# Attention 2 in 64x64 tiles of the array, its banks shared anew, and new orders, in an eight-core transformer kernel

## The edit

Scores and contexts of attention 2 are made of products of 64x64 blocks, without the zeros beside them. For the scores, a tile's rows are one head of each pair and its columns hold the first or the last four pairs; for the contexts it is the other way round. Both batches are done in one call. The scores go to banks 4 and 6, the contexts to 5 and 7, the output to bank 5, the reciprocals to bank 0, the transposed tokens of tiles 1 to 3 to bank 2. The folded query product (a_product) is split into products of 32 output partitions. GpSimd clears only the high part of the keys' matrix. The places of most calls in the lists of all five engines are new; only some of them are shown.

```diff
+        SCORE3, CONTEXT3 = [4, 6], [5, 7]
+
+        def tokens_in(t):
+
+            return bank[2 if t else 0][:, 0:2 * P]
+
+        def of_batch(x, b):
+
+            return x.rearrange("p (k b n) -> p k b n", k=4, b=2)[:, :, b]
...
-                (rows_in, (0, 1, 3)),
-                (keys_in, (2, 6)),
-                (early_in, (4,)),
-                (weights_in, (5, 8, 9)),
-                (context_in, (7,)),
-                (head_query, (10, 13, 18, 22)),
-                (head_out, (11, 14, 20, 23)),
+                (rows_in, (0, 1, 5)),
+                (keys_in, (2, 4)),
+                (early_in, (3,)),
+                (weights_in, (7, 8, 9)),
+                (context_in, (6,)),
+                (head_query, (10, 13, 19, 23)),
+                (head_out, (11, 14, 21, 22)),
                 (late_in, (12,)),
                 (halves_in, (15,)),
                 (tables_in, (16,)),
-                (bias_in, (17,)),
-                (rope_swapped, (19,)),
-                (rope_keys, (21,)),
+                (bias_in, (18,)),
+                (rope_swapped, (17,)),
+                (rope_keys, (20,)),
                 (expert_weights, (24, 25)),
...
-                blocks = (kbd, vbd)[n // 2][:, bass.ts(n % 2, TILES // 2)]
-                g.memset(blocks.rearrange("p t k b n -> p (t k b n)").bitcast(F32), 0.0).then_inc(l_bz, 1)
+                blocks = kbd[:, bass.ts(n, TILES // 2), 0].rearrange("p t b n -> p t (b n)").bitcast(F32)
+                g.memset(blocks, 0.0).then_inc(l_bz, 1)
...
-                    half_b = slice(64 * b, 64 * b + 64)
-                    g.tensor_tensor(cT[:, p, 1, :, half_b], cf[:, b].rearrange("p (k n) -> p k n", k=8),
-                                    cT[:, p, 0, :, half_b], ALU.subtract).then_inc(l_cl, 1)
+                    pairs = slice(4 * b, 4 * b + 4)
+                    g.tensor_tensor(cT[:, p, 1, pairs], cf[:, b].rearrange("p (k n) -> p k n", k=4),
+                                    cT[:, p, 0, pairs], ALU.subtract).then_inc(l_cl, 1)
...
-                (a_values, (8, 10, 19, 20)),
-                (zero_blocks, (30, 31, 40, 49)),
-                (l_keys, (36, 32, 37)),
-                (l_values, (50, 42, 51)),
-                (l_plow(0), (54, 56, 62, 66)),
-                (l_clow(0), (60, 64, 70, 72)),
+                (a_values, (7, 10, 15, 20)),
+                (zero_blocks, (19, 27)),
+                (l_keys, (28, 26, 31)),
+                (l_values, (45, 38, 50)),
+                (l_plow(0), (52, 54, 59, 65)),
+                (l_clow(0), (57, 62, 68, 72)),
...
-                a.wait_ge(l_bz, 4)
...
-                    a.activation(PTf[:, b], bank[4][:, :], ACT.Exp, scale=1.0 / (S_L * S_K)).then_inc(l_exp, 1)
+                    a.activation(PTf[:, b], bank[SCORE3[b]][:, :], ACT.Exp, scale=1.0 / (S_L * S_K)).then_inc(l_exp, 1)
...
-                    a.activation(rb3[:, b], bank[6][:, :], ACT.Copy).then_inc(l_re, 1)
+                    a.activation(rb3[:, b], bank[0][:, :], ACT.Copy).then_inc(l_re, 1)
...
                 for c in range(2):
                     for h in range(GROUP):
-                        last = pe.matmul(bank[2][:, (c * GROUP + h) * CD:(c * GROUP + h + 1) * CD], wq_in[:, p, h, c * P:(c + 1) * P],
-                                         vsb[:, h, :], start=True, stop=True)
+                        for q in range(4):
+                            last = pe.matmul(bank[2][32 * q:32 * q + 32, (c * GROUP + h) * CD:(c * GROUP + h + 1) * CD],
+                                             wq_in[:, p, h, c * P + 32 * q:c * P + 32 * q + 32], vsb[:, h, :], start=True, stop=True)
...
                 if t:
-                    pe.wait_ge(l_te, t)
-                    pe.wait_ge(l_tl, t)
+                    pe.wait_ge(l_mx, 2 * t)
                 else:
                     pe.wait_ge(f_xe, TILES)
                 for c in range(2):
-                    last = pe.transpose(bank[0][:, c * P:(c + 1) * P], ln3.out[:, p, c * P:(c + 1) * P], idf)
+                    last = pe.transpose(tokens_in(t)[:, c * P:(c + 1) * P], ln3.out[:, p, c * P:(c + 1) * P], idf)
                 last.then_inc(l_tr, 1)
...
-            def l_scores(b):
-
-                def f(t, p):
-                    if b == 0:
-                        pe.wait_ge(l_nm, t + 1)
-                        pe.wait_ge(l_kl, 2)
-                        pe.wait_ge(l_ql, 2 * t + 2)
-                    if 2 * t + b:
-                        pe.wait_ge(l_exp, 2 * t + b)
-                    else:
-                        pe.wait_ge(ld_halves, 16)
-                        pe.wait_ge(f_h, 2 * TILES)
-                    dst = bank[4][:, :].rearrange("p (k n) -> p k n", k=8)
-                    for n, (kp, qp) in enumerate(((0, 0), (0, 1), (1, 0))):
-                        pe.matmul(dst, kbd[:, t, kp, b], qa[:, p, qp, :, 64 * b:64 * b + 64], start=(n == 0), stop=False)
-                    for k in range(PAIRS1):
-                        last = pe.matmul(bank[4][:, 64 * k:64 * k + 64], sel1[:, k, :], nm3[:, p, 64 * b:64 * b + 64],
-                                         start=False, stop=(k == PAIRS1 - 1))
+            def l_scores(t, p):
+
+                pe.wait_ge(l_nm, t + 1)
+                pe.wait_ge(l_ql, 2 * t + 2)
+                if t:
+                    pe.wait_ge(l_exp, 2 * t)
+                else:
+                    pe.wait_ge(l_kl, 2)
+                    pe.wait_ge(ld_halves, 16)
+                    pe.wait_ge(f_h, 2 * TILES)
+                    pe.wait_ge(f_he, TILES)
+                for n, (kp, qp, b) in enumerate((kp, qp, b) for kp, qp in ((0, 0), (0, 1), (1, 0)) for b in range(2)):
+                    for r in range(2):
+                        rows = slice(64 * r, 64 * r + 64)
+                        for c in range(2):
+                            pe.matmul(of_batch(bank[SCORE3[r]][64 * c:64 * c + 64], b), kbd[rows, t, kp, b, rows],
+                                      qa[rows, p, qp, 4 * c:4 * c + 4, 64 * b:64 * b + 64], start=(n == 0), stop=False)
+                for r in range(2):
+                    for k in range(4):
+                        last = pe.matmul(bank[SCORE3[r]][:, k * P:(k + 1) * P], sel1[:, r, k, :], nm3[:, p], start=False, stop=(k == 3))
                     last.then_inc(l_s, 1)
-                return f
 
             def l_sums(t, p):
 
@@ -1324,56 +1333,55 @@
                     pe.wait_ge(l_rc, t)
                 else:
                     pe.wait_ge(ld_halves, 16)
-                for n, (s, kh, pp, kl) in enumerate((s, kh, pp, kl) for s in range(2) for kh in range(2) for pp in range(2) for kl in range(4)):
-                    k = 4 * kh + kl
-                    last = pe.matmul(bank[3][32 * kl:32 * kl + 32, P:P + SEQ], cnt[:, s, k, :], PT3[:, p, pp, s, 64 * k:64 * k + 64],
-                                     start=(n < 4), stop=(n >= 28))
+                for n, (b, r, pp, k) in enumerate((b, r, pp, k) for b in range(2) for r in range(2) for pp in range(2) for k in range(4)):
+                    last = pe.matmul(bank[3][32 * k:32 * k + 32, P:P + SEQ], cnt[:, b, 4 * r + k, :],
+                                     PT3[:, p, pp, r, k * P + 64 * b:k * P + 64 * b + 64], start=(n < 4), stop=(n >= 28))
                 last.then_inc(l_sum, 1)
 
-            def l_recips(b):
-
-                def f(t, p):
-                    if b == 0:
+            def l_recips(c):
+
+                def f(t, p):
+                    if c == 0:
                         pe.wait_ge(l_rl, 2 * t + 2)
-                    if 2 * t + b:
-                        pe.wait_ge(l_re, 2 * t + b)
+                    if 2 * t + c:
+                        pe.wait_ge(l_re, 2 * t + c)
                     else:
-                        pe.wait_ge(f_he, TILES)
+                        pe.wait_ge(l_te, 1)
+                        pe.wait_ge(l_tl, 1)
                     for k in range(PAIRS1):
-                        last = pe.matmul(bank[6][:, 64 * k:64 * k + 64], selr[:, b, k, :], rr3[:, p],
+                        last = pe.matmul(bank[0][:, 64 * k:64 * k + 64], selr[:, c, k, :], rr3[:, p],
                                          start=True, stop=True)
                     last.then_inc(l_rb, 1)
                 return f
 
-            def l_weighted(b):
-
-                def f(t, p):
-                    if b == 0:
-                        pe.wait_ge(l_vl, 2)
-                    if 2 * t + b:
-                        pe.wait_ge(l_c, 2 * t + b)
-                    else:
-                        pe.wait_ge(f_h, 2 * TILES)
-                    pe.wait_ge(l_ph, 2 * t + b + 1)
-                    pe.wait_ge(l_pl, 2 * t + b + 1)
-                    for n, (vp, pp) in enumerate(((0, 0), (0, 1), (1, 0))):
-                        last = pe.matmul(bank[5][:, :], vbd[:, t, vp, b], PT3[:, p, pp, b], start=(n == 0), stop=(n == 2))
-                    last.then_inc(l_pv, 1)
-                return f
+            def l_weighted(t, p):
+
```

(148 more changed lines are left out.)

259 lines of the change are left out of this document (107 added, 152 removed).

## The computation

```python
x = x + tanh(g_xattn[0]) * attention1(layernorm(x), ctx)     # 32 heads of 8
x = x + tanh(g_ffn[0]) * ternary_ffn(layernorm(x))           # 1024 hidden
x = x + tanh(g_xattn[1]) * attention2(layernorm(x), ctx)
x = x + tanh(g_ffn[1]) * moe(layernorm(x))                   # 8 experts of 176, best 2

def attention2(hidden_q, kv_c):         # 16 heads of 128, latent 64
    q_hk = (hidden_q @ Wq.T).reshape(b, s, H, K)
    q_big = einsum('bshk,hkq->bshq', q_hk, w_kc_q)
    kv_rope = kv_c * cos[None] + rotate_half(kv_c) * sin[None]
    q_r = einsum('bshq,hqr->bhsr', q_big, W_qr)
    k_r = einsum('bld,hdr->bhlr', kv_rope, W_kr)
    attn = softmax(einsum('bhsr,bhlr->bhsl', q_r, k_r), axis=-1)
    ctx_c = einsum('bhsl,bld->bhsd', attn, kv_rope)
    ctx_lat = einsum('bhsd,hkd->bshk', ctx_c, w_kc_kv)
    return ctx_lat.reshape(b, s, H * K) @ Wo.T
```

## Baseline

| | us |
|---|---|
| device time, three runs | 158.65, 160.22, 160.49; median 160.22 |
| span of the profiled execution, slowest core (core 7) | 158.4 |
| spans of the eight cores | 154.5 to 158.4 |
| PE busy | 143.2 (90%) |
| PE weight loads (PEld) | 105.5 (67%) |
| DVE busy | 113.9 (72%) |
| ACT busy | 113.4 (72%) |
| POOL busy | 90.6 (57%) |
| chain that ended last, PE's share | 58% |

### Profiler output for the unedited kernel

One profiled execution on the slowest core, in us unless ns is written; L12 is line 12 of the kernel. 1 busy time (PEld: TensorE's weight loads), 2 busy tenths in 40 slices (PEclk: granted clock), 3 DMA queues, 4 the chain that ended last, 5 costly groups with the idle time before them and its releaser, 6 DMA issues.

```text
span 158.4 us, 4446 instructions; the slowest of 8 cores (154.5 to 158.4 us)
## 1 busy us (share of the span) xinstructions
PE 143.2 (90%) x1670; PEld 105.5 (67%) x1670; DVE 113.9 (72%) x274; ACT 113.4 (72%) x218; POOL 90.6 (57%) x167
## 2 busy tenths in 40 slices
PE   2973998998899979999999799999899999999993
PEld 0251545846645465878777557777479999999982
DVE  6595497979749939989886596946977787964341
ACT  3427699998999537867469898778649989546520
POOL 6606341683275784774464737686557386586660
PEclk9999699999999999999999999999999999999999
DMA  6799999992069993000274600000000000010000
GB/s 121 163 276 319 309 253 333 263 412 72 5 175 272 264 231 123 4 0 0 50 320 105 263 0 4 4 0 4 2 4 0 0 6 4 0 37 2 33 33 33
DMA packets 6948, 17.83 MB, mean 113 GB/s; under 512 B 2000, under 2 KB 3536, under 8 KB 6160
## 3 DMA queue, kind: packets, MB, share of 16 engines
q1 hardware_dynamic: 6928, 17.56, 37.9%
HBM read 17.00 MB, written 0.52 MB: 111 GB/s over the span
## 4 chain that ended last, share of the span: by engine, by line
PE 58%; DMA 12%; DVE 8%; ACT 7%; SPq 7%; issue 4%; POOL 2%; DVEq 0%; POOLq 0%
PE bank L1435 9%; PE bank L1480 8%; DMA arena<-in_w 6%; DMA arena<-in_Wo 6%; PE bank L1263 6%; PE bank L1376 5%; PE bank L1068 4%; PE bank L1311 3%; PE bank L1360 3%; SPq L453 3%; PE bank L1205 2%; PE bank L1232 2%; PE bank L1113 2%; PE bank L1457 1%; PE bank L1036 1%
## 5 line engine op out<-in xcount | busy, mean ns | idle before, releaser
L213 POOL TENSOR_TENSOR arena<-arena,half 128x1 f32<-128x1 f32 x16 | 10.7, 671 | 14.2 <-DVE arena L202 14.2
L1435 PE MATMUL bank<-arena,w1T 128*128 128x128 f16 x264 | 16.3, 219 | 0.0
L1480 PE MATMUL bank<-w2T,arena 128*128 128x256 f16 x132 | 15.7, 272 | 0.1
L688 POOL TENSOR_TENSOR arena<-arena 128x512 f16<-128x512 f32 (+1 forms) x12 | 12.6, 1058 | 5.3 <-ACT arena L973 5.3
L1036 PE MATMUL bank<-wA 128*128 128x512 f16 x36 | 12.7, 487 | 3.1 <-DVE wA L1546 3.1
L1435 PEld LDWEIGHTS bank<-arena,w1T 128*128 128x128 f16 x264 | 15.2, 98 | 0.1
L1632 DVE TENSOR_REDUCE arena<-bank 128x8 f32<-128x512 f32 x16 | 10.7, 687 | 5.9 <-PE bank L1113 5.9
L1480 PEld LDWEIGHTS bank<-w2T,arena 128*128 128x128 f16 x132 | 12.7, 98 | 1.8 <-POOL arena L688 0.4
L1263 PE MATMUL bank<-arena,wA 128*128 128x128 f16 x192 | 12.4, 219 | 0.7 <-DVE arena L1758 0.6
L696 POOL TENSOR_TENSOR arena<-arena 128x512 f16<-128x512 f32 x8 | 9.6, 1209 | 5.1 <-ACT arena L925 5.1
L961 ACT ACTIVATE arena<-bank,late 128x128 f32<-128x128 f32 x44 | 12.3, 386 | 0.3 <-PE bank L1435 0.3
(11 more groups left out here) (206 smaller groups left out, 385.5 us busy)
## 6 DMA issues: line engine op xcount, KB each, us to landing
arena<-in_w SPq DMA_DIRECT2D x3, 1024.0 KB, 13.0
arena<-in_Wq SPq DMA_DIRECT2D x4, 512.0 KB, 9.4
arena<-in_Wo SPq DMA_DIRECT2D x4, 512.0 KB, 11.4
arena<-in_Cq SPq DMA_DIRECT2D x4, 384.0 KB, 8.9
arena<-in_w1T SPq DMA_DIRECT2D x1, 1408.0 KB, 7.0
arena<-in_w2T SPq DMA_DIRECT2D x1, 1408.0 KB, 7.5
halves<-in_halves SPq DMA_DIRECT2D x1, 1280.0 KB, 15.3
arena<-in_Dq SPq DMA_DIRECT2D x4, 192.0 KB, 8.4
```

The costliest lines, as they stand in the source:

```text
L213: g.tensor_tensor(ln.rs[:, p, :], ln.ve[:, p, :], half[:, :], ALU.pow).then_inc(ln.rstd, 1)
L688: g.tensor_tensor(hs[:, p, 1, part], hf[:, p, part], hs[:, p, 0, part], ALU.subtract).then_inc(e_hs, 1)
L1435: last = pe.matmul(bank[HID4[(p + c) % 2]][:, (j - j0) * P:(j - j0 + 1) * P], w1T[:, wp, k, j * P:(j + 1) * P], xT4[:, p, xp, k, :], start ...
L1480: last = pe.matmul(bank[OUT4[t]][:, 0:D], hs[:, p, hp, j * P:(j + 1) * P], w2T[:, wp, j, :], start=False, stop=(j == EB - 1 and n == 2))
```

## A guess before measuring

It took attention 2 to be bound by TensorE. Tiles 3.5 us and query product 0.5 us took 160.2 down by 4.0 to 156.2; with some saving turning into waits, it said 156.8 us, in 153.5 to 160.3.

## Timing with the edit

The kernel now needs 7.0% more time.

| | before | after |
|---|---|---|
| device time, median us (range) | 159.44 (158.35 to 160.49) | 169.1 (167.95 to 170.11) |
| ratio, with its 95% interval | 1 | 1.070 (1.062 to 1.079) |
| profiled execution: span of the slowest core | 158.4 | 166.1 (its own device time 167.95) |
| PE, PE weight loads busy | 143.2, 105.5 | 143.2, 104.5 |
| DVE, ACT, POOL busy | 113.9, 113.4, 90.6 | 119.4, 114.5, 95.8 |

The kernel became 7% slower. VectorE runs as many instructions as before (274) and is busy 5.5 us longer; GpSimd runs two fewer (165) and is busy 5.2 us longer.

A forecast was written before the change was run, and what follows sets the result against it.

The forecast's parts named there:

- That attention 2 is bound by TensorE, and that faster products reach the end: Attention 2: TensorE busy 5.00 of 5 us from 95 to 100 us; savings in its chain of matmul groups mostly reach the end.
- The saving of the tiles, 3.5 us,: Scores and contexts of attention 2: 5.3 us saved if all four quadrants overlap, 2.2 us at 44 ns a product; 3.5 taken.
- The folded query product, from 2.00 to 1.4 us a call: Float32 query product split into 64 small ones, perhaps 1.4 us; three or four calls near the path counted as 0.5 us.
- The new orders counted as even: Call lists: possibly filling the gap at 85 to 90 us was set against an added wait; no net gain or loss.
- one gap of TensorE, at 85 to 90 us: TensorE busy 3.67 of 5 us there; the new orders may fill the idle time, with no size given for the gain.
- one wait that the joined batches add: Attention 2: both batches' scores wait for the later half of the queries, exponentials queue behind them; no size given.
- its way to the slow side: Attention 2: small tiles overlap only in part and exponential-to-context latency is exposed, about 0.6 us a tile, giving 161.5 us.

## Afterwards

### Why the prediction was wrong

It forecast 156.8 us, in 153.5 to 160.3; the new kernel takes 169.1, 7% more than before. The main cause is the rearrangement around the tiles, above all the new lists, in which each engine works off its calls. Between the end of the ternary network and the end of the experts TensorE now waits 10.2 us instead of 2.3 (cores at full clock), and with the old products put back into the new kernel it still waits 9.4. Everything but the tiles costs about 13 us together, and the tiles gave back 3.0. Of the 13, the share of the lists alone was parted from that of the joined calls and new banks only for the stretch before attention 2.

- **That attention 2 is bound by TensorE, and that faster products reach the end.** This held. With the 128x128 products of the scores and contexts put back into the new kernel it took 172.5 us, ratio 1.089 (1.084 to 1.094) to the kernel before, where the new kernel has 1.070 (1.062 to 1.079).
- **The saving of the tiles, 3.5 us,** bounded by 44 ns a product on one side and by full overlap on the other. About right: a call of 24 products takes 0.79 us instead of 1.32 for six products of 128x128, 33 ns each, which over eight calls is 4.2 us of TensorE. 3.0 us of it reached the end by the ratios, and 3.2 us, of 82.4, in the stretch from the end of the ternary network to the end of the experts on cores at full clock. The Trainium skill, TensorEngine Tiling (Array Packing), section Key Properties, says that different tiles can load weights and multiply in parallel; the trace agrees, with 0.79 us where six times 256 columns at the old rate are 0.66 and 24 times, one behind the other, would be 2.64.
- **The folded query product, from 2.00 to 1.4 us a call.** It takes 1.51, so the price was about right. What reached the end, counted as 0.5 us, was not measured.
- **The new orders counted as even.** This is the step that failed. The prediction weighed one gap of TensorE, at 85 to 90 us, that new lists might fill, against one wait that the joined batches add. It priced neither, and of the other engines it named only the exponentials behind that wait and GpSimd's clearing, while the diff gave most calls of five engines a new place. What the runs showed in its place is a loss of about 13 us for all that was rearranged. With the old code, tiles and banks under the new lists the stretch up to the end of the ternary network took 66.0 to 70.0 us instead of 61.9 to 63.6; that run took 179.5 us in all, though a part of its loss behind that stretch comes from calls that had to be split: on its slowest core TensorE waited 1.6 and 1.9 us for the first batch's banks, instead of 0.3 and 0.4. The tail of the prediction was of the same kind: its way to the slow side was small tiles and a bare latency, at 161.5 us, and no rival spoke of the lists.
- **What in the lists costs it, as far as shown.** First, VectorE and GpSimd hold each other: in the new kernel VectorE's four long instructions for the experts' low weights (1.5 to 2.2 us) run beside GpSimd's short ones for normalisation and routing, and GpSimd's subtractions (1.09 us) beside two short ones of VectorE. With the long four cut to 64 columns (which leaves the low parts out of the result), the new kernel fell from a ratio of 1.070 to 1.033, 6.0 us, and the kernel before did not move (0.998, with 0.994 to 1.002). Between the end of the ternary network and the end of the experts, on cores at full clock, the cut gave 3.4 of the 5.8 us lost there. Routing instructions of 0.21 and 0.25 us had been taking up to 1.44. Second, in the stretch before attention 2 a call stands in front of one that TensorE needs: GpSimd waited 2.2 us for the transposed context with the next normalisation behind it. That this wait costs what the stretch lost was not shown: moving it away put other calls in front of TensorE's, that stretch grew by 3.3 us, and the kernel took 171.0 us. Third, TensorE's clock, which the prediction left out. In one execution, the cores whose granted clock stayed at full speed needed 79.1 to 79.2 us from the end of the ternary network to the end of the experts, and those where it fell 80.5 to 82.1, with the same waits of TensorE, 9.9 to 10.2 us. So the clock adds about 1.3 to 3 us on five of the eight cores. Stages of core 3 of the new kernel, then of core 7 (busy us of TensorE, weight loads, VectorE, ScalarE and GpSimd, granted clock, DMA share, GB/s):

```profile
85.00:90.00 5.00, 4.84 (x119) 4.24 (x120) 4.21 (x6) 4.14 (x7) 3.65 (x3) 1.00 0.01 3
135.00:140.00 5.00, 5.00 (x77) 4.82 (x75) 4.30 (x13) 3.19 (x10) 2.38 (x5) 1.00 0.01 3
```

```profile
85.00:90.00 5.00, 3.15 (x35) 2.62 (x31) 4.41 (x6) 3.72 (x8) 3.05 (x2) 0.77 0.03 10
135.00:140.00 5.00, 4.03 (x35) 3.76 (x36) 2.27 (x7) 3.56 (x11) 4.48 (x8) 0.66 0.01 3
```

Core 7's 0.77 and 0.66 are a mixture of 2.4 and 1.2 GHz: by the microsecond, the clock is at 0.50 from 88 to 91 and from 136 to 138 us. TensorE had been busy only 1.14 of the 3 us up to 88, and 0.03 of the 2 up to 136. That such waits bring the fall is not shown. Core 3 had the like of them, busy 1.15 of 3 us up to 85 and none of 2 up to 132, and kept full speed. In the kernel before, core 7 was at 1.00 in every stage from 20 us on, but the clock fell on others: on core 4 to 0.50 from 31 to 34 us, behind a pause of about 1.2 us, and on core 0 to 0.81 from 124 to 127 us, with TensorE busy throughout.

- **What stays open.** Two attempts to repair the lists, by moving three and four calls, gave 1.6 us by the ratios and lost 1.3, in both cases within overlapping intervals. With the low weights cut and the reciprocals in PSUM, the stretch from the end of the ternary network to the end of the experts still took 74.4 us on its best cores, 1.0 more than before, and the tiles should have brought it about 3 below. The calls joined for both batches, and the output's bank that the next tile's contexts wait for, were not tried alone. The trace of the new kernel shows only 0.2 us of TensorE's idle time for that bank on core 7; what the joined calls do to the waits for VectorE is not parted from what the lists do.

### What to carry to other kernels

A diff that renumbers the lists of in-order engines is a change of its own, and here it seems the larger one: price it, or give the range room for it, even when the change of the arithmetic is certain. In the profile, compare the mean time of short VectorE and GpSimd instructions between kernels; one that takes four times as long and ends with a long one of the other engine is held, and shows up in no wait. Work off the path is only free where it runs: the same long instructions cost one kernel nothing and the other 6 us (3.4 of them at equal clock, behind the ternary network), and moving them by a few places can carry them from one victim to the next.

### What the runs showed of the hardware

Some instructions of VectorE and GpSimd that work on the SBUF hold each other for a whole instruction: a cast of 128x24 took 1.44 us instead of 0.21 beside a VectorE instruction of 1.49, and a VectorE instruction on 128x64 took 1.02 us instead of 0.25 beside a subtraction of GpSimd. It was not held with its input in PSUM: 0.27 us beside the same subtraction. Nor is every VectorE instruction on the SBUF held: BATCH_NORM_STATS2 on 128x256 took 0.41 us beside two such subtractions of 2.15 us in all. The Trainium skill, SBUF — State Buffer, section "SBUF: two separate sides", describes this as a lock on a pair of ports, which whoever starts first keeps to its end, and only for some forms of VectorE's instructions; the runs agree in both directions.

64 float32 products of 128x32 by 64 columns took 1.51 us, 24 ns each, where 16 of 128x128 took 2.00 us; the narrow form is the faster one although it loads as many weights.
